# The last graph's new state joined on TensorE by I and -I, and the weight products ahead of unit 0

## What was changed

At the end, VectorE writes (z - 1) * n of the last graph to a buffer of its own, and no longer forms h. TensorE transposes z * h by a matmul with I and adds the transposed (z - 1) * n by a matmul with -I into the same bank. GpSimd makes -I in the course of the loop. The centred x2 of the last graph stands in PSUM, and both tiles of its h2 are scaled on VectorE, where ScalarE had one. The product of the last graph is called step by step, and three warm matmuls (`keep_up`) are dropped. At the start, `w_first` and `w_rest` are loaded second and third, and all five `unite` stand ahead of the gate products of unit 0. The lists of steps of all four engines are written anew in between; on GpSimd the bias additions at the end stand in another order.

```diff
+        ident, minus_ident = sb("ident", [P, P]), sb("minus_ident", [P, P])
...
+        x2, x3, h2 = per(B, "x2_", [P, N]), per(B, "x3_", [P, N]), per(B, "h2_", [P, N])
...
+        last_t, last_g, last_y, last_c = [ps_r, ps_z], [ps_p[1], ps_p[0]], [ps_z, ps_r], ps_c[1]
...
                 sp.dma_start(adjts[c][:], adj_t[c]).then_inc(in_adj_t[c], 16)
 
             load_x(0)
+            sp.dma_start(wf[:], w_first).then_inc(in_first, 16)
+            sp.dma_start(wm[:], w_rest).then_inc(in_rest, 16)
             sp.dma_start(wr[:], w_recur).then_inc(in_recur, 16)
-            sp.dma_start(wf[:], w_first).then_inc(in_first, 16)
             load_x(1)
-            sp.dma_start(wm[:], w_rest).then_inc(in_rest, 16)
...
-            def keep_up(count):
-
-                pe.wait_ge(h_done, UNITS - 1)
-                for _ in range(count):
-                    nc.tensor.matmul(ps_c[0][:, 0:P], warm[:], warm[:], start=True, stop=True)
...
-            def flip_last(t):
-
-                pe.wait_ge(h_done, UNITS + t)
+            def flip_last_old(t):
+
+                pe.wait_ge(zh_done, UNITS)
                 pe.wait_ge((r_done, z_done)[t], UNITS)
-                nc.tensor.transpose(last_t[t][:, 0:P], tile(h[LAST], t), ident[:]).then_inc(hend_ready[LAST], 1)
+                nc.tensor.matmul(last_t[t][:, 0:P], tile(zh[LAST], t), ident[:], start=True, stop=False)
+
+            def flip_last_new(t):
+
+                pe.wait_ge(zn_done, UNITS + t)
+                pe.wait_ge(minus_ident_done, 1)
+                nc.tensor.matmul(last_t[t][:, 0:P], tile(zn_last, t), minus_ident[:], start=False,
+                                 stop=True).then_inc(hend_ready[LAST], 1)
...
-            def conv_g_last(t):
-                pe.wait_ge(in_adj_t[LAST], 16)
-                pe.wait_ge(h2_by_act[LAST], 1)
-                pe.wait_ge(end_by_dve[LAST], H2_TILE1)
-                pe.wait_ge(g_done[1 + t], 1)
-                for i in range(K):
-                    a = i * N + t * P
-                    last = nc.tensor.matmul(last_g[t][:, 0:P], tile(h2[LAST], i), adjts[LAST][:, a:a + P],
-                                            start=(i == 0), stop=(i == K - 1))
-                last.then_inc(last_g_ready[t], 1)
+            def conv_g_last(t, i):
+
+                pe.wait_ge(end_by_dve[LAST], H2_LAST[i])
+                if i == 0:
+                    pe.wait_ge(g_done[1 + t], 1)
+                    pe.wait_ge(in_adj_t[LAST], 16)
+                a = i * N + t * P
+                last = nc.tensor.matmul(last_g[t][:, 0:P], tile(h2[LAST], i), adjts[LAST][:, a:a + P],
+                                        start=(i == 0), stop=(i == K - 1))
+                if i:
+                    last.then_inc(last_g_ready[t], 1)
...
-            warm_up(10); flip(0); unite(0); hn(0); r_h(0); z_h(0); unite(1); unite(2); unite(3)
-            gather_hi(0); gather_lo(0); flip(1); unite(4); r_hi(0); z_p(0); gather_hi(1)
-            gather_lo(1); r_h(1); z_h(1); flip(2); r_lo(0); r_hi(1); z_p(1); hn(1); gather_hi(2)
...
-            r_lo(18); hn(18); gather_lo(19); z_h(18); flip_end(1); z_p(18); new_p(18); r_h(19)
-            r_hi(19); r_lo(19); hn(19); z_h(19); z_p(19); flip_end(2); new_p(19); conv_g(0)
-            keep_up(2); keep_up(1); flip_last(0); conv_y(0); flip_last(1); conv_g(1); conv_g(2)
-            conv_y(1); conv_g_last(0); conv_g_last(1); conv_y(2); conv_y_last(0); conv_y_last(1)
+            warm_up(10); flip(0); unite(0); unite(1); unite(2); unite(3); unite(4); r_h(0)
+            gather_hi(0); gather_lo(0); hn(0); z_h(0); flip(1); r_hi(0); z_p(0); gather_hi(1)
...
+            r_h(19); r_hi(19); r_lo(19); hn(19); z_h(19); z_p(19); flip_end(2); new_p(19); conv_g(0)
+            flip_last_old(0); flip_last_old(1); flip_last_new(0); flip_last_new(1); conv_y(0)
+            conv_g(1); conv_g(2); conv_y(1); conv_g_last(0, 0); conv_g_last(1, 0); conv_g_last(1, 1)
+            conv_y(2); conv_g_last(0, 1); conv_y_last(1); conv_y_last(0)
...
-            def scale_last_h2():
-                act.wait_ge(inv2d_done[LAST], 1)
-                act.wait_ge(end_by_dve[LAST], CENTERED)
-                nc.scalar.activation(tile(h2[LAST], 0), tile(t2, 0), ACT.Copy,
-                                     scale=inv2d[LAST][:, 0:1]).then_inc(h2_by_act[LAST], 1)
...
-            v_high(); t_high(0); first_n_hi(0); u_high0(); copy_u(1); first_n_hi(1); copy_u(2)
-            copy_u(3); p_high(0); t_high(1); copy_u(4); norm1(2); p_high(1); first_n_hi(2)
-            update_gate(0); reset_gate(0); t_high(2); norm1(3); p_high(2); reset_gate(1)
...
-            reset_gate(18); p_high(19); update_gate(18); candidate(18); reset_gate(19); relu_h2(0)
-            update_gate(19); candidate(19); copy_g(0); relu_h2(1); relu_h2(2); copy_g(1); scale_y(0)
-            scale_last_h2(); copy_g(2); scale_y(1); copy_last_g(); store(1)
+            first_n_hi(0); t_high(0); u_high0(); v_high(); copy_u(1); copy_u(2); copy_u(3)
+            copy_u(4); p_high(0); first_n_hi(1); t_high(1); norm1(2); p_high(1); first_n_hi(2)
+            reset_gate(0); update_gate(0); t_high(2); update_gate(1); norm1(3); p_high(2)
...
+            update_gate(18); candidate(18); reset_gate(19); relu_h2(0); update_gate(19)
+            candidate(19); copy_g(0); relu_h2(1); relu_h2(2); scale_y(0); copy_g(1); copy_g(2)
+            scale_y(1); copy_last_g(); store(1)
...
             def last_new_part(t):
-                a = tile(c_bank[UNITS - 1], t)
                 dve.wait_ge(n_done, UNITS)
                 dve.wait_ge(z_done, UNITS)
-                nc.vector.scalar_tensor_tensor(a, tile(z_g[LAST], t), 1.0, a, ALU.subtract, ALU.mult).then_inc(zn_done, 1)
-
-            def last_new_h(t):
-                dve.wait_ge(zn_done, UNITS + t)
-                dve.wait_ge(zh_done, UNITS)
-                nc.vector.tensor_tensor(tile(h[LAST], t), tile(zh[LAST], t), tile(c_bank[UNITS - 1], t),
-                                        ALU.subtract).then_inc(h_done, 1)
+                nc.vector.scalar_tensor_tensor(tile(zn_last, t), tile(z_g[LAST], t), 1.0, tile(c_bank[UNITS - 1], t),
+                                               ALU.subtract, ALU.mult).then_inc(zn_done, 1)
...
             def center_last():
                 dve.wait_ge(end_by_dve[LAST], MOMENTS2[LAST])
                 for t in range(K):
-                    last = nc.vector.tensor_scalar(tile(t2, t), tile(x2[LAST], t), mv2[LAST][:, 0, t:t + 1], 0.0,
+                    last = nc.vector.tensor_scalar(tile(last_c, t), tile(x2[LAST], t), mv2[LAST][:, 0, t:t + 1], 0.0,
                                                    ALU.subtract, ALU.max)
                 last.then_inc(end_by_dve[LAST], 1)
 
-            def scale_last_h2():
+            def scale_last_h2(t):
                 dve.wait_ge(inv2d_done[LAST], 1)
-                dve.wait_ge(end_by_dve[LAST], CENTERED)
-                nc.vector.tensor_scalar(tile(h2[LAST], 1), tile(t2, 1), inv2d[LAST][:, 1:2], None,
+                if t == 0:
+                    dve.wait_ge(end_by_dve[LAST], CENTERED)
+                nc.vector.tensor_scalar(tile(h2[LAST], t), tile(last_c, t), inv2d[LAST][:, t:t + 1], None,
                                         ALU.mult).then_inc(end_by_dve[LAST], 1)
...
             nc.vector.memset(warm[:], 1.0).then_inc(warm_ready, 1)
-            stats1(0); moments1(0); add_eps(0); norm1(0); t_low(0); stats1(1); moments1(1)
-            add_eps(1); u_low0(); first_n_lo(0); norm1(1); edges(0); stats1(2); moments1(2)
...
-            negate_mean2(0); reset_h(18); p_low(19); conv_x2(1); stats2(1); new_part(18)
-            moments2(1); new_h(18); reset_h(19); scale2(1); negate_mean2(1); conv_x2(2); stats2(2)
-            moments2(2); last_new_part(0); scale2(2); negate_mean2(2); last_new_h(0)
-            last_new_part(1); last_new_h(1); last_x2(0); last_x2(1); last_stats2(0); last_stats2(1)
-            moments2(3); scale2(3); center_last(); scale_last_h2(); copy_last_g(); result(2)
-            last_result(1); last_result(0)
+            stats1(0); moments1(0); add_eps(0); norm1(0); first_n_lo(0); u_low0(); stats1(1)
+            moments1(1); t_low(0); add_eps(1); edges(0); stats1(2); moments1(2); add_eps(2)
+            norm1(1); bias_rz(); edges(1); negate_mean(2); p_low(0); first_n_lo(1); t_low(1)
...
+            reset_h(18); p_low(19); conv_x2(1); stats2(1); new_part(18); moments2(1); new_h(18)
+            scale2(1); reset_h(19); conv_x2(2); stats2(2); moments2(2); negate_mean2(1); scale2(2)
+            last_new_part(0); last_new_part(1); negate_mean2(2); last_x2(0); last_x2(1)
+            last_stats2(0); last_stats2(1); moments2(3); scale2(3); center_last(); scale_last_h2(0)
+            scale_last_h2(1); copy_last_g(); result(2); last_result(1); last_result(0)
...
+            def negative_identity():
+                pool.wait_ge(ident_done, 1)
```

(90 more changed lines are left out.)

66 lines of the change are left out of this document (23 added, 43 removed).

## The program it belongs to

```python
h = jnp.maximum(_layernorm(x), 0.0)
x = x + gnn0(h)                    # x: (32, 256, 128) float32
h = jnp.maximum(_layernorm(x), 0.0)
x = x + gnn1(h)

# gnn0, five layers:
A = (adj != 0)
for l in range(5):
    m = einsum('bnd,de->bne', h, weight[l])
    agg = einsum('bij,bid->bjd', A, m)
    # GRU cell: r and z by sigmoid, n = tanh(i_n + r * h_n)
    h = (1.0 - z) * n + z * h      # (times a node mask at the end)

# gnn1:
d = (sum(adj, -1) + 1e-05) ** -0.5
out = (d * adj * d) @ (x @ weight) + bias
```

## Baseline

| | |
|---|---|
| time, median of 3 runs | 82.49 us (82.47 to 82.57) |
| profiled execution, its own time | 81.23 us |
| span of its slowest core | 79.4 us (cores: 78.5 to 79.4) |
| granted TensorE clock, by core | 0.997 to 1.000 |
| busy share of the span: PE, DVE, ACT, POOL | 94%, 71%, 73%, 62% |
| chain that ended last, by engine | PE 78%, DVE 7%, POOL 5%, DMA 3%, issue 3% |

### One profiled run, no edit

One profiled execution on the slowest core, in us unless ns is written; L12 is line 12 of the kernel. 1 busy time (PEld: TensorE's weight loads), 2 busy tenths in 40 slices (PEclk: granted clock), 3 DMA queues, 4 the chain that ended last, 5 costly groups with the idle time before them and its releaser, 6 DMA issues.

```text
span 79.4 us, 1847 instructions; the slowest of 8 cores (78.5 to 79.4 us)
## 1 busy us (share of the span) xinstructions
PE 74.3 (94%) x560; PEld 70.2 (88%) x560; DVE 56.1 (71%) x178; ACT 57.7 (73%) x163; POOL 49.2 (62%) x79
## 2 busy tenths in 40 slices
PE   4999999999999999999999999999999999999650
PEld 4975758999999999999999999999999988997540
DVE  0334999989874787475679675966698699987370
ACT  6125278998979777799798697994988665977600
POOL 4044727799993663849365259494976297589910
PEclk9999999999999999999999999999999999999998
DMA  0959999400000000000000000000000000000124
GB/s 15 187 182 304 310 298 305 187 8 4 0 4 0 4 0 8 0 0 0 0 0 0 8 0 0 0 0 0 0 8 0 0 4 0 0 0 0 59 79 135
DMA packets 2889, 4.19 MB, mean 53 GB/s; under 512 B 320, under 2 KB 1600, under 8 KB 2880
## 3 DMA queue, kind: packets, MB, share of 16 engines
q1 hardware_dynamic: 2736, 3.94, 16.6%
q10 hardware_dynamic: 144, 0.13, 0.5%
HBM read 3.55 MB, written 0.52 MB: 51 GB/s over the span
## 4 chain that ended last, share of the span: by engine, by line
PE 78%; DVE 7%; POOL 5%; DMA 3%; issue 3%; DVEq 0%; POOLq 0%
PE ps_t L228 6%; PE ps_p L247 6%; PE ps_p L257 6%; PE ps_c L288 3%; PE ps_c L275 3%; DMA xs<-x 3%; PE ps_c L277 3%; PE ps_c L276 3%; PE ps_p L211 3%; PE ps_z L288 3%; PE ps_c L290 3%; PE ps_z L290 3%; PE ps_c L295 3%; PE ps_r L275 3%; PE ps_z L295 3%
## 5 line engine op out<-in xcount | busy, mean ns | idle before, releaser
L824 POOL TENSOR_TENSOR zh<-z_g,h 128x256 f32<-128x256 f32 x20 | 14.9, 748 | 13.6 <-ACT z_g L485 13.2
L817 POOL TENSOR_TENSOR h_lo<-h,h_hi 128x256 fp32r<-128x256 f32 x16 | 11.8, 738 | 2.6 <-ACT h_hi L473 2.5
L628 DVE SCALAR_TENSOR_TENSOR ps_c<-ps_c,wr,r_g 128x256 f32<-128x256 f32 x20 | 9.8, 489 | 5.0 <-ACT r_g L479 4.8
L479 ACT ACTIVATE r_g<-ps_r,b_rz 128x256 f32<-128x256 f32 x19 | 9.0, 475 | 3.2 <-PE ps_r L295 3.1
L634 DVE SCALAR_TENSOR_TENSOR ps_c<-z_g,ps_c 128x256 f32<-128x256 f32 x19 | 8.1, 426 | 3.8 <-ACT ps_c L490 3.6
L485 ACT ACTIVATE z_g<-ps_z,b_rz 128x256 f32<-128x256 f32 x19 | 9.0, 475 | 2.2 <-PE ps_z L295 2.1
L620 DVE TENSOR_TENSOR p_lo<-ps_p,p_hi 128x256 fp32r<-128x256 f32 x20 | 8.4, 420 | 2.6 <-ACT p_hi L469 2.3
L490 ACT ACTIVATE ps_c<-ps_c,wr 128x256 f32<-128x256 f32 x20 | 9.0, 449 | 1.0 <-PE ps_c L295 0.6
L469 ACT ACTIVATE p_hi<-ps_p 128x256 fp32r<-128x256 f32 x20 | 7.6, 382 | 2.1 <-PE ps_p L257 1.6
L257 PE MATMUL ps_p<-edge,n_lo 128*128 128x256 f32 x40 | 8.2, 286 | 0.0
L640 DVE TENSOR_TENSOR h<-zh,ps_c 128x256 f32<-128x256 f32 x19 | 7.9, 414 | 0.4
(11 more groups left out here) (142 smaller groups left out, 254.6 us busy)
## 6 DMA issues: line engine op xcount, KB each, us to landing
adjs<-adj SPq DMA_DIRECT2D x4, 256.0 KB, 6.3
adjts<-adj_t SPq DMA_DIRECT2D x4, 256.0 KB, 7.7
xs<-x SPq DMA_DIRECT2D x4, 128.0 KB, 5.4
out<-y SPq DMA_DIRECT2D x3, 128.0 KB, 1.7
wf<-w_first SPq DMA_DIRECT2D x1, 256.0 KB, 4.4
wm<-w_rest SPq DMA_DIRECT2D x1, 256.0 KB, 5.4
wt<-w_tail SPq DMA_DIRECT2D x1, 196.0 KB, 7.1
wr<-w_recur SPq DMA_DIRECT2D x1, 195.0 KB, 3.5
```

The lines of the kernel that those rows point to most:

```text
L479: nc.scalar.activation(r_g[graph(k)][:], r_bank[k][:, 0:N], ACT.Sigmoid, bias=b_rz[:, 0:1]).then_inc(r_done, 1)
L628: nc.vector.scalar_tensor_tensor(a, a, b_hh[:, 2:3], r_g[c][:], ALU.add, ALU.mult).then_inc(rhn_done, 1)
L817: nc.gpsimd.tensor_tensor(h_lo[c][:], h[c][:], h_hi[c][:].bitcast(F32), ALU.subtract).then_inc(h_lo_done, 1)
L824: nc.gpsimd.tensor_tensor(zh[c][:], z_g[c][:], h[c][:], ALU.mult).then_inc(zh_done, 1)
```

## A guess before measuring

Bound: TensorE at the front, a chain across VectorE, TensorE and GpSimd after the last candidate. The terms 0.57 + 0.5 + 0.1, about 1.15 us of gain, gave 81.35 us, range 80.7 to 82.3.

## Timing with the edit

Slower: a run takes 5.8% more time than it did.

| | before | after |
|---|---|---|
| time, median | 82.48 us (81.31 to 82.57, 4 runs) | 86.79 us (86.60 to 86.98, 4 runs) |
| ratio | 1 | 1.0577, 95% interval 1.0433 to 1.0721 |
| spans of the cores in the profiled execution | 78.5 to 79.4 us | 78.1 to 84.8 us |
| granted TensorE clock, mean of a core | 0.997 to 1.000 | 0.832 to 0.836 on six cores, 1.000 on two |

The change made the kernel 5.8% slower.

The account below looks back on a forecast made before the run.

Parts of the forecast that it names:

- 0 to 0.2 us of gain for the new start: At the front, bound by TensorE: only the 0.18 us pause ahead of the first gather can go, 0 to 0.2 us.
- nothing for the long middle, whose work is the same in another order: Long middle of the kernel: same work in another order, so no gain or loss counted.
- The rival that was named: TensorE stream: later landing of graph 1's x and recurrent weights, with new orders, adds 1.5 us waits; 82.8 us; slower: 0.10.
- Start and middle: Front and long middle together: 0.1 us in the sum, from 0 to 0.2 us at the front and nothing for the middle.
- No h on VectorE for the last graph, no bias addition ahead of the last root: Kernel's end: two subtractions leave VectorE, last statistics come 0.57 us sooner, counting fully because the 0.73 us bias addition follows the root.
- h2 on VectorE alone: Last graph's h2 scaling: two tiles on VectorE take 0.6 to 0.8 us against 0.74 for one; no gain or loss.
- The last product in single steps: Last graph's product: two of four steps start on the first tile, one follows graph 2's output product; 0.5 us less TensorE work.

## Looking back

### Why the prediction was wrong

The forecast was 81.35 us, with the removal of work from the end of the chain as its reason. Measured were 86.79 us. The step that failed is the one that counted 0 to 0.2 us of gain for the new start and "nothing for the long middle, whose work is the same in another order": it took for granted that the same matmuls run at the clock of the rows before.

**The main cause, shown.** With the new start (the weights loaded sooner, all five weight products ahead of the first gate product, the other engines' first steps to match) the granted clock of a core falls from 1.00 (2.4 GHz) to 0.81, in the profiled execution between 10 and 11 us, and stays there to the end. It fell on at least four of eight cores in all five executions of the changed kernel, and in none of 33 executions of the kernel before. In the profiled one, the cores that fell took 84.4 to 84.8 us and did 152 matmul records in 20 us; the two that kept 1.00 took 78.1 and 78.2 us and did 169. With only the new start put into the kernel before, the time was 88.37 us, and the clock fell in four executions of four; with only the old start put back into the changed kernel it was 80.84 us, and the clock held in nine of ten. These two ran on one chip, beside 19 executions of the kernel before without a fall.

**What in the start does it, in part argued.** With the changed kernel's own instructions, but a tile of ones for the weights in the last two of the five products, the time was 80.80 us and nothing fell; with everything real and one small matmul of ones behind each of the products two to five it was 80.82 us and nothing fell. Each was executed four times. Both keep the order of loads and at least the amount of TensorE's work, so neither can be the reason alone; what they have in common is that the row of real products ahead of the gate products is broken or weakened. Two things hold this back from being shown. The changed kernel, which fell in five executions of five, was not run beside these two, on their chip; a near relative of it, with the fifth product moved back, fell there once in four. And a whole row is neither needed nor enough on a single core: in the changed kernel one core waited 0.42 us ahead of the fifth product and fell, and one ran the row without a pause and didn't.

The Trainium skill, "TensorE: Matmul & The Clock Gate", Part 1, describes a peak-current limiter that takes TensorE to 13/16 of 2.4 GHz, and says that operands of all zeros or all ones don't set it off. The traces agree with both: 0.81 is that step, and with a tile of ones as the stationary operand alone the clock stayed at 1.00. That it is current, and not something else that goes with the data, no run here measured.

**The rival that was named was the wrong one.** The strongest way to the other side was said to be waits in TensorE's stream from the later landing of w_recur and of x of graph 1, 82.8 us. On the core of the changed kernel whose clock stayed there is no such cost: it reached the last transpose of the loop at 67.51 us, where the same core of before did at 67.77 us. The prediction never asked what a denser stream does to the clock of eight cores, though it saw that TensorE was 94% busy at a clock of 0.997 to 1.000, which leaves nothing to gain and something to lose.

**The terms of the sum, where the clock stayed, were right in total.** On core 0 the last result came 1.16 us sooner; the forecast was 1.15 us. By terms:

- Start and middle: 0.1 us forecast, 0.26 us measured (67.77 less 67.51 us). It is the difference of two things: with the old start and the new order of the middle, the stretch from the transposes of unit 1 to the last transposes took 0.2 us longer than before on every core, so the start must have given about 0.5 us, and "nothing for the middle" was 0.2 us off even at the full clock.
- No h on VectorE for the last graph, no bias addition ahead of the last root: 0.57 us forecast. From the last transposes of the loop to the root it was 72.40 - 67.77 = 4.63 us and is 71.63 - 67.51 = 4.12 us: 0.51 us. Before, the bias addition ended at 72.25 us and VectorE's input for the root at 72.32 us, so both had to come sooner, as the prediction had it.
- h2 on VectorE alone: no gain and no loss forecast. From the root's start to the end of h2 it was 1.49 us and is 1.35 us: 0.14 us gained, the two tiles taking 0.61 us where the one had taken 0.75 us. The prediction put the 0.74 to 0.75 us down to GpSimd working beside it, but an addition of GpSimd's runs beside the two tiles as well (72.31 to 73.03 us); the input now stands in PSUM, and whether that is the reason was not tried.
- The last product in single steps: 0.5 us forecast, half of it came. From the end of h2 to the last result it was 2.99 us and is 2.74 us: 0.25 us. The forecast counted TensorE's work alone. The first tile's second step now stands behind graph 2's output product, and its result goes over ScalarE's copy and a last matmul, for which VectorE waits 0.21 us at the end.

The measured time without the falling clock, 80.84 us with the old start and 80.82 us with the broken row, is 0.8% and 1.9% under the kernel before on its chip (intervals 0.5% to 1.1% and 0.8% to 3.0%). The forecast gain, 1.15 us, is 1.4%; it lies within the second interval, and the first kernel does without what the new start gives. The falling clock costs five times as much: 6.0 us by the medians, 6.3 us between two cores of one execution.

That the total of 1.16 us met the forecast to 0.01 us is in part luck: the start and h2 gave more than forecast, the middle, the statistics and the last product less.

**Open.** How large a break the row needs, which other engines take part in the fall, and why one pair of cores keeps its clock beside others that fall, was not tried. The kernel with the fifth product moved back fell once in four, with waits of its own, and doesn't decide whether four in a row are few enough. One execution of ten with the old start fell too, so the old start makes the fall rare in this kernel and doesn't rule it out.

### What to carry to other kernels

On a kernel that keeps eight TensorEs over 90% busy, look at the granted clock of every core in several executions before judging a change by its chain; a gap closed at the start can cost more than it saves: here the clock that fell at 11 us stayed down to the end of the kernel. To tell such a loss from a longer chain, compare the cores of one execution with each other: if some are faster than before and others slower, and the slower ones do fewer of the same instructions in a fixed stretch in which TensorE never waits (here 152 against 169 in 20 us), it is the clock. And where a row of heavy matmuls is suspected, small matmuls of ones in between are a cheap test. Here they may also be the cure: with four of them, 0.22 us each on TensorE, no execution of four fell and the time was 6.0 us lower, though the kernel without them wasn't run beside it.

### What the runs showed of the hardware

- The fall goes by pairs of cores: in each execution that fell, cores 0 and 1, 2 and 3, 4 and 5, or 6 and 7 fell together. In one execution of the kernel before with the five products first only cores 0 and 1 fell, in the profiled one of the changed kernel all but these. The same page of the Trainium skill ("TensorE: Matmul & The Clock Gate", Part 1) says that the limiter takes a whole die of four; here cores 0 and 1 stayed at 1.000 beside cores 2 and 3 at 0.836 and 0.835, and the measurement decides.
- Eight cores can run a dense stream of matmuls without a fall to 0.81: in 33 executions of the kernel before no core's mean clock was under 0.989; in the profiled one TensorE did 170 to 171 matmul records in 20 us.
- The data of an operand seem to decide: the same row of instructions, begun at the same clock, was followed by a fall in five executions of five with the real weights, and in none of four each with ones for five or for two of the stationary operands. The runs with ones were not on the chip where the new start alone fell four times in four.
- The row alone doesn't: in one execution cores 0 and 1 of the changed kernel ran it and kept 1.000.
- At 0.81 the pace of matmuls fell less than the clock: 152 against 169 to 171 records in 20 us, 10 to 11% fewer, where the clock has 19% less.
- A wait of 2.73 us on TensorE was followed by a clock of 0.50 from 9 to 14 us on the slowest core, so that a load order that costs 2.7 us of waiting cost 4.15 us of time. On core 7 a wait of 1.67 us in the same place left the mean clock of the core at 0.999.
